# Layer 0 experts on gapless rows: 131 indexed blocks and 20 passes of one expert in place of 152 blocks

**Trace summary.** One profiled execution on the slowest core, in us unless ns is written; L12 is line 12 of the kernel. 1 busy time (PEld: TensorE's weight loads), 2 busy tenths in 40 slices (PEclk: granted clock), 3 DMA queues, 4 the chain that ended last, 5 costly groups with the idle time before them and its releaser, 6 DMA issues. The chain is left out here.

```text
span 2052.1 us, 47209 instructions
## 1 busy us (share of the span) xinstructions
PE 1704.3 (83%) x14383; PEld 1487.0 (72%) x14383; DVE 1117.6 (54%) x3547; ACT 875.4 (43%) x1800; POOL 790.7 (39%) x840
## 2 busy tenths in 40 slices
PE   5888419999999999999999597888866409999990
PEld 3555319999999999999999364555655408888880
DVE  2788816666656665666565693776577701222214
ACT  2655314444444444444444384555411104444440
POOL 6888741111111111111111352333278744554550
PEclk9989759999999999999999798998866559999995
DMA  5333231221222222222221474222111027666647
GB/s 131 111 104 101 67 91 47 54 59 47 54 55 50 58 52 49 61 49 49 61 49 34 130 277 150 84 85 83 29 41 39 16 67 217 182 173 164 167 124 252
DMA packets 227940, 190.61 MB, mean 93 GB/s; under 512 B 27428, under 2 KB 197447, under 8 KB 225779
## 3 DMA queue, kind: packets, MB, share of 16 engines
q1 hardware_dynamic: 198880, 147.16, 26.6%
q0 software_dynamic: 20224, 32.04, 5.1%
q10 hardware_dynamic: 8594, 8.40, 1.2%
HBM read 112.60 MB, written 85.24 MB: 96 GB/s over the span
## 5 line engine op out<-in xcount | busy, mean ns | idle before, releaser
L1048 POOL DMA_INDIRECT YT<-e_y_t,e_place x152 | 148.5, 977 | 698.2 <-DVE e_y_t L1175 681.5
L1065 PE MATMUL ps<-e_xT,e_w1s 128*128 128x128 f32 x2432 | 323.1, 276 | 0.4 <-ACT e_xT L1124 0.4
L1071 PE MATMUL ps<-e_xT,e_w3s 128*128 128x128 f32 x2432 | 322.2, 276 | 0.0
L1087 PE MATMUL ps<-w,e_g_t 128*128 x2432 | 321.3, 275 | 0.0
L1117 ACT ACTIVATE e_gate_t<-ps 128x512 f32<-128x512 f32 x304 | 181.5, 597 | 285.0 <-PE ps L1065 285.0
L1065 PEld LDWEIGHTS ps<-e_xT,e_w1s 128*128 128x128 f32 x2432 | 297.7, 193 | 0.6 <-ACT e_xT L1124 0.6
L1071 PEld LDWEIGHTS ps<-e_xT,e_w3s 128*128 128x128 f32 x2432 | 297.0, 193 | 0.0
L1087 PEld LDWEIGHTS ps<-w,e_g_t 128*128 128x128 f32 x2432 | 295.7, 192 | 0.2 <-issue 0.2
L1161 DVE TENSOR_TENSOR e_g_t<-e_gate_t,ps 128x512 f32<-128x512 f32 x304 | 209.2, 688 | 105.6 <-PE ps L1071 103.6
L2147 POOL DMA_INDIRECT YT<-i_y_t,i_place x160 | 155.4, 971 | 177.9 <-DVE i_y_t L2205 87.4
L1143 DVE COPY e_w3s<-w 128x512 f32 x304 | 130.1, 428 | 165.8 <-issue 165.1
(11 more groups left out here) (275 smaller groups left out, 2659.5 us busy)
## 6 DMA issues: line engine op xcount, KB each, us to landing
i_w<-in_L_ffn_W SPq DMA_DIRECT2D x64, 512.0 KB
f_bd<-BD SPq DMA_DIRECT2D x128, 128.0 KB, 2.7
BD<-d_pos SPq DMA_DIRECT2D x15, 1024.0 KB, 4.9
XS<-filler SPq DMA_DIRECT2D x38, 325.0 KB, 4.5
w<-in_L_ffn_W SPq DMA_DIRECT2D x48, 256.0 KB
e_x<-XS SPq DMA_DIRECT2D x152, 70.0 KB
YT<-filler SPq DMA_DIRECT2D x38, 256.0 KB, 4.4
i_x<-XS SPq DMA_DIRECT2D x64, 130.0 KB
```

Of the source, the lines that this page charges most:

```text
L1048: nc.gpsimd.indirect_dma_start(out=YT0, out_offset=bass.IndirectOffsetOnAxis(ap=place[:, n % RING:n % RING + 1], axis=0), in_=y[:, n % RIN ...
L1065: last = nc.tensor.matmul(p1[p][:, bass.ts(c, P)], w1s[:, p, bass.ts(c, P)], xT[:, m % 2, :], start=True, stop=True)
L1071: last = nc.tensor.matmul(p3[p][:, bass.ts(c, P)], w3s[:, p, bass.ts(c, P)], xT[:, m % 2, :], start=True, stop=True)
L1087: last = nc.tensor.matmul(py[p][:, 0:D], g[:, p, c, :], w2[:, bass.ds(e, 1), c, :].rearrange("p o d -> p (o d)"), start=(c == 0), stop=(c ...
```

**Old kernel.**

| what | before |
|---|---|
| median of three executions | 2059.01 us |
| profiled execution: its own time | 2053.76 us |
| profiled execution: span | 2052.1 us |
| busy share of the span: TensorE / VectorE / ScalarE / GpSimd | 83% / 54% / 43% / 39% |
| first and last start of the scatter of a block (L1048) | 311.6 us, 1135.7 us |
| mean granted TensorE clock over the span | 0.902 |
| indirect scatters of L1048: count, busy, mean | 152, 148.5 us, 977 ns |

**Task.**

```python
gp = softmax(xf @ Wr + br)                    # 4 groups: the best 2 are kept
ep = softmax(einsum('nd,gde->nge', xf, Wgate) + bgate)   # 4 experts of a group: the best 2 are kept
w_exp = zeros.at[..., eidx].set(ern)          # their normalised shares
tw = (w_group[:, :, None] * w_exp * SCALE).reshape(N, E)
for e in range(E):
    h = silu(xf @ W1[e]) * (xf @ W3[e])
    out = out + tw[:, e:e + 1] * (h @ W2[e])
```

**Patch.** The classes of a group now stand behind each other in one list without gaps, as "virtual" rows: only a group is rounded up to whole blocks, so there are at most 128 + 3 = 131 blocks. An index per lane and block (`source`, worked out on VectorE behind the plan) says from which row of XS0 a lane is fetched, and GpSimd fetches the block with an indirect DMA. A row carries a share for each of the 16 experts. The pair of a block is that of its first row. Where a block holds the border of two classes, rows behind the border may need an expert that the block's pair lacks: 20 extra passes ("seams", five for each group) fetch such a block again, run one expert whose number is fixed in the program (so W1, W3 and W2 are read in place), gather what YT0 holds for these rows (`earlier`), add to it, and scatter the sum. The fill of one block per class at the end of its region (24 DMAs) is dropped.

The core of the diff. In the routing of the attention stage, the columns of a row:

```diff
-ROW0 = D + 3 * G0
+ROW0 = D + E0 + G0
-BLOCKS0 = TOKENS * PICKS0 // P + G0 * EPG0 * (EPG0 - 1) // 2
+BLOCKS0 = TOKENS * PICKS0 // P + G0 - 1
+ADDED0 = (2, 3, 2, 1, 3)
+TURNS = MATES - 1
+SEAMS0 = G0 * TURNS
+WORKS = BLOCKS0 + SEAMS0
...
-            for c in range(CLASSES):
-                at = sp.value_load(padded[0:1, c:c + 1], min_val=0, max_val=SPARE0 - P)
-                sp.dma_start(XS0[bass.ds(at, P), :], filler0[:]).then_inc(s["a_filled"], 16)
...
+                V.tensor_tensor(worth[:], by_group[:, :, :, 1:], bc(gain[:], 1, [P, 2, SUPER, G0]),
+                                ALU.mult).then_inc(s["r_worth"], 1)
+                dve.wait_ge(s["r_worth"], done(u))
+                for a in range(2):
+                    last = V.tensor_tensor(spread[:, a], pick[:, a, :, 1:, :], bc(worth[:, a], 3, [P, SUPER, G0, EPG0]),
+                                           ALU.mult)
```

Behind the plan, at the end of the attention stage, on VectorE:

```diff
             planned()
+            seams()
...
+                for part in range(2):
+                    for c in range(half):
+                        last = V.tensor_scalar(reached[:, c, :], virtual[:], flat_edge[:, part * half + c:part * half + c + 1],
+                                               jump[:, part * half + c:part * half + c + 1], ALU.is_ge, ALU.mult)
+                    last.then_inc(s["t_reached"], 1)
+                    dve.wait_ge(s["t_reached"], 2 * part + 1)
+                    V.tensor_reduce(line[:, part], reached[:].rearrange("p c o -> p o c"), AX.X,
+                                    ALU.add).then_inc(s["t_reached"], 1)
...
+                V.tensor_tensor(source[:], line[:, 0], virtual[:], ALU.add).then_inc(s["t_source"], 1)
```

In the expert stage, SyncE and GpSimd:

```diff
+    MAIN = BLOCKS0 * PER
+    UNITS = MAIN + SEAMS0
...
         def _(sp):
-            for n in range(BLOCKS0):
-                row = planned(sp, n, 0, ROWS0 - P)
-                reuse(sp, s["e_pT"], n, RING)
-                reuse(sp, s["e_tags"], n, RING)
-                sp.dma_start(x[:, n % RING, :], XS0[bass.ds(row, P), :]).then_inc(landed[n % RING], 16)
...
         def _(pool):
-            for n in range(BLOCKS0):
-                pool.wait_ge(s["e_y"], PER * done(n))
+            def fetch(n):
+                reuse(pool, s["e_pT"], n, RING)
+                reuse(pool, s["e_tags"], n, RING)
+                nc.gpsimd.indirect_dma_start(
+                    out=x[:, n % RING, :].bitcast(I32), out_offset=None, in_=XS0.bitcast(I32),
+                    in_offset=bass.IndirectOffsetOnAxis(ap=source[:, n:n + 1], axis=0)).then_inc(landed[n % RING], 16)
+            def earlier(n):
+                r = n % RING
+                pool.wait_ge(s["e_tags"], done(n))
+                pool.wait_ge(out[r], 16 * (n // RING))
+                nc.gpsimd.indirect_dma_start(
+                    out=had[:, r, :], out_offset=None, in_=YT0,
+                    in_offset=bass.IndirectOffsetOnAxis(ap=place[:, r:r + 1], axis=0), bounds_check=TOKENS * PICKS0 - 1,
+                    oob_is_err=False).then_inc(had_in[r], 16)
+            def scatter(n):
+                pool.wait_ge(s["e_y"], done(last_unit(n)))
                 nc.gpsimd.indirect_dma_start(
                     out=YT0, out_offset=bass.IndirectOffsetOnAxis(ap=place[:, n % RING:n % RING + 1], axis=0),
...
+            for n in range(-RING + 1, WORKS):
+                if n + RING - 1 < WORKS:
+                    fetch(n + RING - 1)
+                if n == BLOCKS0:
+                    for m in range(BLOCKS0 - RING, BLOCKS0):
+                        pool.wait_ge(out[m % RING], 16 * (m // RING + 1))
+                if n >= BLOCKS0:
+                    earlier(n)
+                if n >= 0:
+                    scatter(n)
```

TensorE reads the weights of an extra pass in place, and ScalarE and VectorE copy none for it:

```diff
+                if v < MAIN:
+                    pe.wait_ge(s["e_w1s"], done(v))
                 for c in range(CH):
+                    of = w1s[:, p, bass.ts(c, P)] if v < MAIN else w1[:, seam(n)[1], bass.ts(c, P)]
+                    last = nc.tensor.matmul(p1[p][:, bass.ts(c, P)], of, xT[:, n % 2, :], start=True, stop=True)
```

VectorE, tags and the weighted sum:

```diff
-                V.tensor_copy(share[:, r, 0:1], x[:, r, bass.ds(group + LOW0, 1)])
-                V.tensor_copy(share[:, r, 1:2], x[:, r, bass.ds(group + HIGH0, 1)])
-                V.tensor_copy(place[:, r:r + 1], x[:, r, bass.ds(group + DEST0, 1)]).then_inc(s["e_tags"], 1)
+                if n < BLOCKS0:
+                    of = bass.ds(planned(dve, n, 0, G0 - 1) + DEST0, 1)
+                    shares = [bass.ds(expert(dve, PER * n + a) + SHARE0, 1) for a in range(PER)]
+                else:
+                    group, e = seam(n)
+                    of, shares = slice(DEST0 + group, DEST0 + group + 1), [slice(SHARE0 + e, SHARE0 + e + 1)]
+                for a, column in enumerate(shares):
+                    V.tensor_copy(share[:, r, a:a + 1], x[:, r, column])
+                V.tensor_copy(place[:, r:r + 1], x[:, r, of]).then_inc(s["e_tags"], 1)
...
+                if v >= MAIN:
+                    dve.wait_ge(had_in[r], 16 * ((n - r) // RING - (BLOCKS0 - r + RING - 1) // RING + 1))
+                    dve.wait_ge(out[r], 16 * (n // RING))
+                    V.scalar_tensor_tensor(y[:, r, :], py[v % 2][:, 0:D], share[:, r, 0:1], had[:, r, :], ALU.mult,
+                                           ALU.add).then_inc(s["e_y"], 1)
```

More of the change, by code:

```diff
@@ L33 @@
 SUPERS = TILES // SUPER
-REGION0 = TOKENS + P
+REGION0 = TOKENS
 SPARE0 = G0 * EPG0 * (EPG0 - 1) // 2 * REGION0
-ROWS0 = SPARE0 + (G0 * EPG0 * (EPG0 - 1) // 2 + 1) * P
+SPARES = G0 + 1
+ROWS0 = SPARE0 + SPARES * P
 ROW = D + 2
@@ L144 @@
 CLASSES = G0 * MATES
-ROW0 = D + 3 * G0
-LOW0, HIGH0, DEST0 = D, D + G0, D + 2 * G0
-TABLES0 = 4
+ROW0 = D + E0 + G0
+SHARE0, DEST0 = D, D + E0
+TABLES0 = 3
+PAIRS0 = ((0, 1), (0, 2), (0, 3), (2, 3), (1, 2), (1, 3))
+ADDED0 = (2, 3, 2, 1, 3)
+FIRST0 = (0, 0, 2, 1, 4)
+TURNS = MATES - 1
+SEAMS0 = G0 * TURNS
+EDGES = MATES + 1
+WORKS = BLOCKS0 + SEAMS0
 def tower(nc, A, out, stop=None):
@@ L195, in tower @@
                 return
-            layer0_experts(nc, sems, ps, ident, filler, plan, w1, w3, w2, XS0, YT0, XS1, YT1)
+            layer0_experts(nc, sems, ps, ident, filler, plan, source, w1, w3, w2, XS0, YT0, XS1, YT1)
             sems.end_stage()
@@ L374, in layer0_attention @@
         descend = sb("r_descend", [P, EPG0])
-        padded = sb("t_padded", [1, CLASSES], I32)
-        count_i = sb("t_count_i", [P, CLASSES], I32)
-        blocks = sb("t_blocks", [P, CLASSES])
+        cum = sb("t_cum", [P, CLASSES + 1])
         unit = sb("t_unit", [P, CLASSES])
-        begin = sb("t_begin", [P, CLASSES + 1])
-        offset = sb("t_offset", [P, CLASSES + 1])
-        step_of = sb("t_step", [P, TABLES0, CLASSES + 1])
+        rows_of = sb("t_rows_of", [P, G0])
+        blocks_i = sb("t_blocks_i", [P, G0], I32)
@@ new lines, in layer0_attention @@
+        blocks = sb("t_blocks", [P, G0])
+        begin = sb("t_begin", [P, G0 + 1])
+        move = sb("t_move", [P, G0])
+        edge = sb("t_edge", [P, G0, EDGES])
+        base = sb("t_base", [P, G0, EDGES])
+        offset = sb("t_offset", [P, G0 * EDGES])
+        jump = sb("t_jump", [P, G0 * EDGES])
+        virtual = sb("t_virtual", [P, WORKS])
+        lane = sb("t_lane", [P, 1])
+        reached = sb("t_reached", [P, G0 * EDGES // 2, WORKS])
+        line = sb("t_line", [P, 2, WORKS])
@@ L389, in layer0_attention @@
+        inside = sb("t_inside", [P, G0, TURNS, TURNS])
+        first = sb("t_first", [P, G0, TURNS])
+        lowest, highest = sb("t_lowest", [P, TURNS]), sb("t_highest", [P, TURNS])
+        needed = sb("t_needed", [P, G0, TURNS])
+        within = sb("t_within", [P, G0, TURNS])
         pT, pQK, pV, pL, pR, pG, pC = ps[0], ps[1], [ps[2], ps[3]], ps[4], ps[5], ps[6], ps[7]
         PLACES = SUPER * CLASSES
-        ROUTE_B, ROUTE_C = 26, 4
+        ROUTE_B, ROUTE_C = 23, 4
         s = sems("a_const a_made a_fill a_dests a_steps a_st a_mv a_ve a_rstd a_xn a_pT a_xT a_pQ a_pK a_pV a_qT a_kT "
@@ L491, in constants @@
                                allow_small_or_imprecise_dtypes=True)
-                nc.gpsimd.iota(index[:], pattern=[[P, 2]], base=0, channel_multiplier=1,
+                nc.gpsimd.iota(index[:], pattern=[[P * P, 2]], base=0, channel_multiplier=P,
                                allow_small_or_imprecise_dtypes=True)
@@ L496, in constants @@
                 nc.gpsimd.memset(begin[:], 0.0)
+                nc.gpsimd.memset(cum[:], 0.0)
                 nc.gpsimd.memset(unit[:], 1.0)
+                nc.gpsimd.iota(virtual[:, 0:BLOCKS0], pattern=[[P, BLOCKS0]], base=0, channel_multiplier=1,
+                               allow_small_or_imprecise_dtypes=True)
+                nc.gpsimd.iota(lane[:], pattern=[[0, 1]], base=0, channel_multiplier=1,
+                               allow_small_or_imprecise_dtypes=True)
+                for of in range(G0):
+                    nc.gpsimd.iota(base[:, of, 0:MATES], pattern=[[REGION0, MATES]], base=of * MATES * REGION0,
```

(154 more changed lines are left out.)

58 lines of the change are left out of this document (27 added, 31 removed).

**Forecast.** The prediction took TensorE to bound the expert stage and a round trip through YT0 to bound the extra passes. Its terms, -115 + 133 + 3 + 2 = +23 us, gave 2082 us; it predicted 2081 us, range 2045 to 2110 us.

**Effect.** The kernel now needs 1.1% more time.

| what | kernel before | changed kernel |
|---|---|---|
| median | 2054.99 us (4 executions, 2049.38 to 2064.05) | 2084.91 us (4 executions, 2070.19 to 2087.93) |
| ratio, 95% interval | | 1.011, 1.0067 to 1.0153 |
| profiled execution: own time, span | 2053.76 us, 2052.1 us | 2084.33 us, 2082.6 us |
| mean granted TensorE clock | 0.902 | 0.884 |
| first to last scatter of the expert stage | 311.6 to 1135.7 us | 307.5 to 1147.7 us |

What follows compares the result with a forecast made beforehand.

Steps and rivals of the forecast that it cites:

- The 21 blocks, 115 us: Expert stage, bound by TensorE at 5.46 us a block: removing 21 blocks was to save 115 us.
- 20 turns of 6.6 us, and 3 us ahead of the first: 136 us: Extra passes: each waits for a round trip through YT0, about 133 us for 20, plus 3 us for the last scatters.
- The wait ahead of the first gather: Before the first extra pass: GpSimd waits for the last scatters to land, about 3 us.
- The fetch by index at the start, 2 us: Start of the expert stage: the first block comes by an indirect fetch behind a memset, about 2 us later.
- The index on VectorE costs nothing: End of the attention stage: the index work lies under GpSimd's last scatters and adds no time.
- The two more register loads on VectorE: Main blocks: two loads at about 0.33 us each fit in VectorE's 2.2 us idle per block, adding nothing.
- The strongest rival in the prediction, a turn of 5 us: Extra passes: gather latency partly hidden, GpSimd reacts faster; passes take 100 us, kernel 2049 us; no chance of its own given.

**Why the prediction was right.**

It forecast 2081 us, from a sum of -115 + 133 + 3 + 2 = +23 us (the sum itself gives 2082). The median is 2084.91 us. The direction and the cause held; several terms were off, and two were not in the sum.

**The main cause, shown.** The change takes 21 blocks away and puts 20 passes of half a block's work in their place. A pass costs more than a block, though it holds half the matmuls: 6.31 us against 5.46 us. GpSimd issues each pass's gather from YT0 behind the scatter of the pass before, and that scatter waits for a sum that needs its own gather. With one line moved, so that the gather of a pass goes out ahead of the scatter of the pass before, the same work took 2037.31 us, 48 us less than the changed kernel and less than the kernel before. With the gather left out it took 2019.51 us, with all passes left out 1935.86 us.

**The 21 blocks, 115 us.** Right: 21 intervals at 5.46 us are 114.6 us. TensorE was the limit there before and after.

**20 turns of 6.6 us, and 3 us ahead of the first: 136 us.** A turn is the way from the sum of one pass to the sum of the next. The mechanism was right and the size 10 us too high: the passes took 126.3 us. A turn in the middle measured 6.42 us: 0.80 us to the scatter, 2.60 us for two indirect DMAs, 2.67 us for the gather, 0.35 us for the sum. The gather was taken from another one in the kernel, 2.9 us, and landed in 2.5 us. The 16 turns in the middle had a mean of 6.48 us, which takes about 3 us off the 133. The last three passes have no fetch ahead of them and took about 5.2 us each, which takes off 4 us. The wait ahead of the first gather was mostly hidden: the first pass took 7.07 us, 0.6 us more than the others, in place of 3 us. The Trainium skill, page "DMA: Bandwidth & Descriptors", section "Anatomy of one DMA — SWDGE (gpsimd) path", puts a fixed cost of about 2 us on each DMA that GpSimd issues, most of it the wait until the write is confirmed. The trace comes near: the gather of 64 KB landed in 2.5 us. No run here splits that time into its parts.

**The fetch by index at the start, 2 us.** From the start of the stage, the first scatter came 1.3 us later than before (16.3 against 15.0 us).

**The index on VectorE costs nothing.** Right: it ended at 277.8 us, under GpSimd's scatters, the last of which began at 283.5 us.

**The two more register loads on VectorE: "I add nothing".** This step failed. VectorE's idle time was there, but not where the loads stand. One load had left VectorE idle for 0.41 us ahead of the tags of a block, and three loads leave it idle for 1.74 us, so the two more cost twice the 0.33 us each of the forecast. Timeline of one block, before and after:

```profile
604.53 0.15 DVE L1151 COPY e_share<-e_x 128x1 f32 x1 [0.41 <-issue]
```
```profile
602.58 0.29 DVE L1303 COPY e_share<-e_x 128x1 f32 x2 [1.74 <-issue]
```

In the lines view of 400 to 1000 us, the product that feeds `down` had 72.2 us of idle time ahead of it over 110 blocks, and has 3.8 us now:

```profile
L1161 DVE TENSOR_TENSOR e_g_t<-e_gate_t,ps 128x512 f32<-128x512 f32 x220 | 151.4, 688 | 72.2 <-PE ps L1071 70.3 <-issue 1.3 <-ACT e_gate_t L1117 0.7
```
```profile
L1312 DVE TENSOR_TENSOR e_g_t<-e_gate_t,ps 128x512 f32<-128x512 f32 x219 | 150.2, 686 | 3.8 <-issue 0.7
```

The idle time of 0.65 us a block ahead of it is used up, and the pitch of a block rose from 5.458 to 5.492 us, 4.4 us over 130 intervals. That the loads did this, and not the fetches by index, is argued from these lines; no run put the loads back alone. Without the passes the pitch was 5.48 us, so it isn't theirs.

**Not in the sum: the fill at the start.** The diff cut the spare rows from 25 blocks to 5. The fill of 1750 KB had held up the first gathers of the embedding. The expert stage began 5.4 us earlier; with a fill of 25 blocks put back, its first scatter came 5.2 us later again.

**Not in the sum: the drain at the end.** GpSimd's drain at the end of the expert stage took 9.0 us instead of 3.5 us, which put 5.6 us on the path. It follows the passes (4.1 us with all of them left out, 7.4 us with their gather left out); what in them sets its length stays open.

**Agreement partly by chance.** These terms sum to +17.6 us at the end of the expert stage (-5.4 + 1.3 - 110.2 + 126.3 + 5.6), 5 us under the forecast: the passes 10 us less, the start 5 us less and the fetch 1 us less, the blocks' pitch 4 us more and the drain 6 us more, so the misses in part cancel. Of the 30 us between the two traces, 10 us are the layer 1 attention, whose length goes with TensorE's granted clock (195.3 us at 0.92, 205.8 us at 0.87 in two executions of the kernel before itself). The shortest executions of the two kernels are 2049.4 and 2070.2 us, 21 us apart, and the longest 2067.3 (of all executions of the kernel before) and 2087.9 us, also 21 us apart. The means over eleven executions before and four after are 22 us apart. So the change costs about 20 us, and the 30 us between the medians also holds which length of the layer 1 attention came up more often. Whether the change makes the longer one more likely stays open; with the passes left out all four executions lay within 5 us, and in the one traced that stage was short (192.5 us).

The strongest rival in the prediction, a turn of 5 us, did not happen; a length near it (5.2 us) was seen only in the last three passes, and there because no fetch stood in the way.

**What to carry to other kernels.**

When work is taken out of a stage that one engine fills, look at what the replacement waits for, not at how much it computes: here half the work of a block cost more than a block, because one engine issued each piece's read from memory only after the store of the piece before. If pieces don't depend on each other, write the loads of piece n + 1 ahead of the stores of piece n. Before counting an engine's idle time as room, look at which operation it stands in front of, and whether that is where the new work goes; and look at every size that a constant in the diff sets, since a smaller fill in the first microseconds was worth 5 us here.

**What the runs showed that was not expected.**

- GpSimd's drain at a stage's end isn't constant: it took 3.5 us after 152 scatters (twice the same), 4.1 us after 131 blocks fetched and scattered, 7.4 us after passes with fetch and scatter, 9.0 us after passes with a gather as well (three kernels). Its cause stays open.
- The layer 1 attention, whose code is the same in all seven traces, took from 192.5 to 207.7 us, in step with TensorE's mean granted clock there, 0.94 to 0.86. VectorE's busy time in it stayed at 135.4 us.
- One fill that SyncE issues at 6.1 us decides when the first statistics on gathered rows start: 11.1 to 11.8 us with 370 KB (four kernels), 17.4 us with 1850 KB, and 18.0 us in the kernel before with 1750 KB.
- Register loads on VectorE: the idle time ahead of the operation that uses them was 0.41 us for one load and 1.74 us for three.
